# A decoder layer on eight cores: joint maxima of two banks, FFN steps moved to GpSimd and ScalarE, a new order of work

## The edit

Banks p10 and p11 become the two halves of one PSUM tensor of 1,024 columns with one pair of semaphores, and one maxima operation reads both. Items 0 to 2 sum and centre x2 on GpSimd and shift it on ScalarE; item 3 stays on VectorE. VectorE writes var + EPS and (var + EPS) EPS^2 side by side, and one power operation with the exponents -0.5 and 0.5 gives both numbers that took two steps. The factor of gate and up is multiplied into hidden where gate and up meet, so that the later factor operation on VectorE (hfac) is gone. The list of the order is written anew; it has 13 warm matmuls at the start where there were 10, and 9 near the end where there were 12. The order's text is cut below to its first and last lines.

```diff
+ELSEWHERE = {"km": (1, 2, 3), "qm": (1, 2, 3), "x2": (0, 1, 2), "centre": (0, 1, 2), "shift": (0, 1, 2), "square": (0, 1, 2, 3)}
...
-warm.0 warm.0.1 warm.0.2 fill.0.3 const.0 const.0.1 fill.0.1 sstats.0 warm.0.3 spow.0 z.0 warm.0.4 hmask.0 warm.0.5
-sbase.0 const.0.2 aconst.0 warm.0.6 sstats.1 sbase.0.1 zT.0 warm.0.7 xn.0 fill.0 fill.0.2 spow.1 warm.0.8 kp.0 qp.0
-km.0 aconst.0.1 v.0 s2m.0.1 s1m.0 qc.0 warm.0.9 s1.0 vtake.0 s2m.0 sbase.1 s2m.0.2 s1.0.1 qm.0 kc.0 ctx.0 ctx.0.1
...
-warm.1.1 square.1 xqT.2 xqtake.2 warm.1.2 gate.2 gated.1 great.3 hinv.0 inv.3 fprod.1 fprod.2 fprod.3 shift.3 relu.2
-warm.1.3 warm.1.4 square.2 xqT.3 up.2 hfac.0 xqtake.3 hmax.1 gated.2 hmax.2 hshift.0 hgreat.1 hgreat.2 hinv.1 hinv.2
-warm.1.5 gate.3 hT.0 hfac.1 up.3 warm.1.6 relu.3 square.3 warm.1.7 gated.3 hfac.2 hmax.3 htake.0 dn.0 warm.1.8
-hshift.1 hT.1 warm.1.9 hgreat.3 y.0 hshift.2 htake.1 hinv.3 hfac.3 hshift.3 warm.1.10 hT.2 dn.1 y.1 hT.3 warm.1.11
-htake.2 htake.3 dn.2 dn.3 store.0 store.1 y.2 store.2 y.3 store.3
...
+const.0 const.0.1 fill.0 const.0.2 aconst.0 sstats.0 warm.0 aconst.0.2 warm.0.1 warm.0.2 warm.0.3 warm.0.4 fill.0.1
+spow.0 z.0 warm.0.5 warm.0.6 aconst.0.1 warm.0.7 zT.0 sbase.0 hmask.0 warm.0.8 s2m.0 sbase.0.1 fill.0.2 sbase.0.2
+xn.0 kp.0 km.0 qp.0 s2m.0.1 qc.0 s1m.0 fill.0.3 sstats.1 spow.1 sbase.1 ctx.0 sbase.1.1 ctx.0.1 warm.0.9 kc.0 s1.0
+v.0 vtake.0 s1.0.1 warm.0.10 s2m.0.2 qm.0 s2.0.1 s2.0 s2.0.2 smax.0 z.1 warm.0.11 warm.0.12 sneg.0.1 zT.1 sneg.0
+xn.1 s1m.1 sneg.0.2 sexp.0 sexp.0.2 kp.1 qp.1 kc.1 km.1 qc.1 sexp.0.1 qm.1 wsum.0 s2m.0.3 qm.2 qm.3 km.2 wcross.0
...
+square.1 cnorm.3 xqT.2 up.1 warm.1.2 hgreat.0 xqtake.2 x2.3 gate.2 warm.1.3 relu.2 square.2 warm.1.4 fstats.3
+centre.3 fpow.3 hinv.0 fmax.3 great.3 inv.3 shift.3 gated.1 hmax.1 fprod.3 xqT.3 xqtake.3 up.2 gated.2 hgreat.1
+hmax.2 hinv.1 hgreat.2 hshift.0 gate.3 relu.3 square.3 up.3 gated.3 hinv.2 hT.0 warm.1.5 warm.1.6 warm.1.7 warm.1.8
+htake.0 dn.0 hmax.3 y.0 hshift.1 hshift.2 hgreat.3 hinv.3 hshift.3 hT.1 hT.2 htake.1 store.0 dn.1 hT.3 htake.2
+htake.3 y.1 store.1 dn.2 y.2 store.2 dn.3 y.3 store.3
 """
 
...
-LAST_FILLS = {(B - 2, "hT"): ["b"], (B - 1, "gate"): ["p10"], (B - 1, "up"): ["p11"], (B - 1, "hT"): ["p20"],
+LAST_FILLS = {(B - 2, "hT"): ["b"], (B - 1, "gate"): ["p1"], (B - 1, "up"): ["p1h"], (B - 1, "hT"): ["p20"],
               (B - 1, "dn"): ["p21"]}
 
...
+        both = stack.enter_context(nc.psum_tensor("bank_both", [128, 1024], F32))
         bank = {n: stack.enter_context(nc.psum_tensor(f"bank_{n}", [128, 512], F32))
-                for n in ("p10", "p11", "p20", "p21", "pv", "a", "b", "c")}
+                for n in ("p20", "p21", "pv", "a", "b", "c")}
+        bank |= {"p1": both[:, 0:512], "p1h": both[:, 512:1024]}
...
+            def x2_sum(g, i):
+                if not elsewhere("x2", g):
+                    return
+                pool.wait_ge(taken["b"], nth("b", "cOT", 0, g) + 1)
+                G.tensor_tensor(x2[:, g, :], c_o[:, g, :], x1[:, g, :], ALU.add).then_inc(signal_of("x2", g), 1)
+
+            def centre(g, i):
+                if not elsewhere("centre", g):
+                    return
+                pool.wait_ge(f_stats, N_FSTATS * g + 2)
+                G.tensor_scalar(xc[:, g, :], x2[:, g, :], f_mv[:, g, 0:1], 1.0, ALU.subtract, ALU.mult)\
+                    .then_inc(signal_of("centre", g), 1)
 
...
 
             def fpow(g, i):
 
+                if g == 0:
+                    pool.wait_ge(halves_set, 2)
                 pool.wait_ge(f_stats, N_FSTATS * (g + 1))
-                G.tensor_tensor(f_rstd[:, g, :], f_var[:, g, :], minus_half[:, 0:1], ALU.pow).then_inc(f_powed, 1)
-                pool.wait_ge(f_powed, N_FPOWS * g + 1)
-                G.tensor_scalar(f_small[:, g, 2:3], f_var[:, g, :], f_rstd[:, g, :], EPS, ALU.mult, ALU.mult)\
-                    .then_inc(f_powed, 1)
+                G.tensor_tensor(f_powers[:, g, :], f_var[:, g, :], halves[:], ALU.pow).then_inc(f_powed, 1)
 
...
+            def shift(g, i):
+                if not elsewhere("shift", g):
+                    return
+                act.wait_ge(f_factor, g + 1)
+                act.wait_ge(*of("centre", g))
+                nc.scalar.activation(xr[:, g, :], xc[:, g, :], ACT.Identity, bias=ROUND, scale=f_small[:, g, 1:2])\
+                    .then_inc(signal_of("shift", g), 1)
...
-                for name in ("p10", "p11"):
-                    free(name, "c1", two, g)
+                free("p1", "c1", two, g)
                 for j in range(HPC):
                     for odd in range(2):
                         h = HEADS[2 * two + odd][j]
-                        last = mm(bank[f"p1{odd}"][:, j * S:(j + 1) * S], c_q[half(h), g, h // 2, :],
+                        last = mm(bank["p1h" if odd else "p1"][:, j * S:(j + 1) * S], c_q[half(h), g, h // 2, :],
                                   c_k[half(h), h // 2, g * S:(g + 1) * S], start=True, stop=True,
                                   skip_group_check=True)
-                        if j == HPC - 1:
-                            last.then_inc(filled[f"p1{odd}"], 1)
...
             def up(g, i):
                 free(bank_of("up", g), "up", 0, g)
+                if g == LAST:
+                    pe.wait_ge(taken["p1"], nth("p1", "gate", 0, g))
                 pe.wait_ge(taken["a"], nth("a", "xqT", 0, g) + 1)
...
             def fstats(g, i):
-                dve.wait_ge(c_summed, g + 1)
+                dve.wait_ge(*of("x2", g))
                 moments(g, x2, f_bn, f_mv, f_var, f_stats, N_FSTATS)
+                V.tensor_scalar(f_var[:, g, 1:2], f_mv[:, g, 1:2], EPS, EPS * EPS, ALU.add, ALU.mult)\
+                    .then_inc(f_stats, 1)
...
-                name = f"p1{i}"
-                dve.wait_ge(filled[name], nth(name, "s1m", 0, g) + 1)
-                V.tensor_reduce(s_neg[:, g, i * 2 * HPC:(i + 1) * 2 * HPC],
-                                bank[name][:].rearrange("p (j k) -> p j k", k=NEAR),
-                                AX.X, ALU.max, negate=True).then_inc(taken[name], 1)
-
-            def maxima(g, i):
-                name = f"p1{i % 2}"
-                dve.wait_ge(filled[name], nth(name, "c1", i // 2, g) + 1)
-                V.tensor_reduce(c_neg[:, g, i * HPC:(i + 1) * HPC],
-                                bank[name][:].rearrange("p (j k) -> p j k", j=HPC),
-                                AX.X, ALU.max, negate=True).then_inc(taken[name], 1)
+                dve.wait_ge(filled["p1"], nth("p1", "s1m", 0, g) + 1)
+                V.tensor_reduce(s_neg[:, g, :], both[:].rearrange("p (j k) -> p j k", k=NEAR),
+                                AX.X, ALU.max, negate=True).then_inc(taken["p1"], 1)
+
+            def maxima(g, two):
+                dve.wait_ge(filled["p1"], nth("p1", "c1", two, g) + 1)
+                V.tensor_reduce(c_neg[:, g, two * 2 * HPC:(two + 1) * 2 * HPC],
+                                both[:].rearrange("p (j k) -> p j k", j=2 * HPC),
+                                AX.X, ALU.max, negate=True).then_inc(taken["p1"], 1)
...
-                dve.wait_ge(h_squared, g + 1)
+                if elsewhere("square", g):
+                    dve.wait_ge(*of("square", g))
+                else:
+                    dve.wait_ge(taken[bank_of("gate", g)], nth(bank_of("gate", g), "gate", 0, g) + 1)
+                dve.wait_ge(f_scaled, N_FSCALED * (g + 1))
                 dve.wait_ge(filled[bank_of("up", g)], nth(bank_of("up", g), "up", 0, g) + 1)
-                V.tensor_tensor(hidden[:, g, :], hidden[:, g, :], bank[bank_of("up", g)][:], ALU.mult)\
+                V.scalar_tensor_tensor(out=hidden[:, g, :], in0=hidden[:, g, :], scalar=f_small[:, g, 5:6],
+                                       in1=bank[bank_of("up", g)][:], op0=ALU.mult, op1=ALU.mult)\
...
-                dve.wait_ge(f_scaled, N_FSCALED * (g + 1))
-                V.tensor_scalar(h_small[:, g, 1:2], h_small[:, g, 0:1], f_small[:, g, 5:6], wc[:, 3:4],
+                V.tensor_scalar(h_small[:, g, 1:2], h_small[:, g, 0:1], 1.0 / 127.0, wc[:, 3:4],
                                 ALU.mult, ALU.max).then_inc(h_great, 1)
 
             def h_inverted(g, i):
                 dve.wait_ge(h_great, g + 1)
                 V.reciprocal(h_small[:, g, 2:3], h_small[:, g, 1:2]).then_inc(h_inverse, 1)
 
-            def h_factored(g, i):
-                dve.wait_ge(h_inverse, g + 1)
-                V.tensor_scalar(h_small[:, g, 3:4], h_small[:, g, 2:3], f_small[:, g, 5:6], 127.0, ALU.mult, ALU.mult)\
-                    .then_inc(h_factor, 1)
-
             def h_shift(g, i):
                 if g != LAST:
                     return
-                dve.wait_ge(h_factor, g + 1)
-                V.tensor_scalar(hidden[:, g, :], hidden[:, g, :], h_small[:, g, 3:4], ROUND, ALU.mult, ALU.add)\
+                dve.wait_ge(h_inverse, g + 1)
+                V.tensor_scalar(hidden[:, g, :], hidden[:, g, :], h_small[:, g, 2:3], ROUND, ALU.mult, ALU.add)\
```

(67 more changed lines are left out.)

119 lines of the change are left out of this document (74 added, 45 removed).

## The computation

```python
def _layernorm(x, axis=-1, eps=1e-05):
    m = jnp.mean(x, axis=axis, keepdims=True)
    v = jnp.var(x, axis=axis, keepdims=True)
    return (x - m) / jnp.sqrt(v + eps)
...
# self-attention: an own norm with gamma and beta, q, k, v = W_qkv xn,
# mask = (col <= row) & (col >= row - 32), softmax, W_out, and its input added
x = x + _L0_attn_ref(_layernorm(x, axis=-1), ...)
# cross-attention: q is the normed x, keys and values are ctx_1024; every pair is seen (128 tokens)
x = x + _L0_xattn_ref(_layernorm(x, axis=-1), ctx_1024, ctx_1024)
x = x + _L0_ffn_ref(_layernorm(x, axis=-1), w_gate, w_up, w_down)
...
def act_quant(x):
    scale = 127.0 / jnp.clip(jnp.max(jnp.abs(x), axis=-1, keepdims=True), EPS, None)
    q = jnp.clip(jnp.round(x * scale), -128.0, 127.0) / scale
...
def weight_quant(w):
    scale = 1.0 / jnp.clip(jnp.mean(jnp.abs(w)), EPS, None)
    q = jnp.clip(jnp.round(w * scale), -1.0, 1.0) / scale
...
g = bitlinear(x, w_gate)
u = bitlinear(x, w_up)
h = jnp.square(jax.nn.relu(g)) * u
return bitlinear(h, w_down)
```

## Where the time went without the edit

| what | value |
|---|---|
| time, 3 runs | 71.18 us median, 69.98 to 71.34 |
| the profiled execution's own time | 69.78 us |
| its span, slowest core (core 0) | 68.1 us |
| spans of the cores | 68.1, 65.6, 65.9, 66.0, 65.9, 66.4, 65.9, 68.0 us |
| busy share of core 0 | PE 86%, VectorE 69%, ScalarE 65%, GpSimd 54% |
| granted TensorE clock of core 0, 10 to 15 us, by the microsecond | 1.00, 0.62, 0.50, 0.50, 0.68 |
| VectorE busy on core 0, 39.3 to 48, 48 to 56, 56 to 62 us | 8.42 of 8.7, 7.61 of 8, 5.83 of 6 us |
| PE busy on core 0, 30 to 39.3, 48 to 56, 56 to 62 us | 9.30 of 9.3, 6.76 of 8, 3.94 of 6 us |
| maxima of first cross scores, VectorE, 128x512 (L1002) | 16 of 683 ns |
| shift of x, VectorE, 128x128 (L1069) | 4 of 277 ns |
| 128x128 elementwise on GpSimd (L402, L451) | 453 and 428 ns |
| power step, then factor, on GpSimd, last item (L476, L478) | 56.25 to 56.80, 56.90 to 57.16 us |
| factor of h on VectorE, last item (L1098) | 62.97 to 63.19 us |

### Its profile

One profiled execution on the slowest core, in us unless ns is written; L12 is line 12 of the kernel. 1 busy time (PEld: TensorE's weight loads), 2 busy tenths in 40 slices (PEclk: granted clock), 3 DMA queues, 4 the chain that ended last, 5 costly groups with the idle time before them and its releaser, 6 DMA issues.

```text
span 68.1 us, 2565 instructions; the slowest of 8 cores (65.6 to 68.1 us)
## 1 busy us (share of the span) xinstructions
PE 58.5 (86%) x1012; PEld 36.4 (53%) x1012; DVE 47.1 (69%) x149; ACT 44.3 (65%) x94; POOL 36.6 (54%) x83
## 2 busy tenths in 40 slices
PE   1996589999999999999999999999987694679930
PEld 0324245576666676585777767676654331246610
DVE  2420899806433268578796789999999999999640
ACT  5409216566347355669979999988598376799520
POOL 5697199479999704583396280298083207710000
PEclk9999998569999999999999999999999999999999
DMA  0749871355025520000000000000000000000112
GB/s 0 154 112 227 286 262 48 93 76 61 1 64 87 64 35 0 10 0 5 10 10 0 0 10 0 0 0 10 0 0 0 0 10 0 0 0 0 39 55 61
DMA packets 2955, 3.04 MB, mean 45 GB/s; under 512 B 256, under 2 KB 2688, under 8 KB 2944
## 3 DMA queue, kind: packets, MB, share of 16 engines
q1 hardware_dynamic: 2944, 2.89, 18.8%
HBM read 1.84 MB, written 0.26 MB: 31 GB/s over the span
## 4 chain that ended last, share of the span: by engine, by line
PE 53%; DVE 27%; DMA 8%; issue 5%; ACT 2%; SPq 1%; DVEq 0%
DVE c_neg L1002 9%; DMA x_in<-in_x 8%; PE bank_pv L789 7%; PE bank_p L757 7%; PE bank_p L712 4%; PE bank_p L678 3%; PE bank_p L698 3%; PE bank_c L757 2%; PE bank_b L801 2%; PE bank_b L857 2%; PE bank_b L829 2%; PE bank_a L900 2%; PE bank_p L682 2%; PE bank_a L829 2%; DVE c_o L1013 2%
## 5 line engine op out<-in xcount | busy, mean ns | idle before, releaser
L1002 DVE TENSOR_REDUCE c_neg<-bank_p 128x4 bf16<-128x512 f32 x16 | 10.5, 683 | 0.1
L575 ACT ACTIVATE c_exp<-bank_p 128x512 f32<-128x512 f32 x16 | 8.9, 594 | 1.1 <-PE bank_p L757 0.7
L812 PE MATMUL bank_pv<-zeros 128*128 128x512 bf16 x22 | 8.0, 459 | 1.4 <-DVE zeros L925 1.4
L995 DVE TENSOR_REDUCE s_neg<-bank_p 128x8 bf16<-128x512 f32 x8 | 5.2, 686 | 4.3 <-PE bank_p L678 4.3
L575 ACT ACTIVATE s_exp<-bank_p 128x512 f32<-128x512 f32 x11 | 6.5, 600 | 2.0 <-PE bank_p L757 2.0
L712 PE MATMUL bank_p<-s_qm,s_k 32*32 32x256 f32 (+1 forms) x88 | 6.1, 354 | 0.0
L757 PE MATMUL bank_p<-ident_b,c_neg 128*128 128x128 bf16 x64 | 6.0, 221 | 0.0
L476 POOL TENSOR_TENSOR f_rstd<-f_var,minus_half 128x1 f32<-128x1 f32 x4 | 2.3, 576 | 5.8 <-DVE f_var L956 5.8
L678 PE MATMUL bank_p<-s_km,s_q 32*32 32x256 f32 x96 | 5.4, 383 | 0.0
L789 PE MATMUL bank_pv<-c_exp,c_v 128*18 128x128 f32 x128 | 4.9, 276 | 0.4 <-ACT c_exp L575 0.4
L698 PE MATMUL bank_p<-strip,ident_b 32*32 32x512 bf16 x44 | 4.6, 383 | 0.4 <-ACT strip L512 0.4
(11 more groups left out here) (158 smaller groups left out, 164.7 us busy)
## 6 DMA issues: line engine op xcount, KB each, us to landing
w<-in_w_second SPq DMA_DIRECT2D x1, 832.0 KB, 8.0
c_k<-c_kparts SPq DMA_DIRECT2D x12, 64.0 KB
c_kT<-in_ctx_t SPq DMA_DIRECT2D x1, 256.0 KB, 6.0
c_kn<-in_ctx_k SPq DMA_DIRECT2D x1, 256.0 KB, 8.3
out<-y_out SPq DMA_DIRECT2D x4, 64.0 KB, 1.6
w<-in_w_first SPq DMA_DIRECT2D x1, 193.0 KB, 3.7
x_in<-in_x SPq DMA_DIRECT2D x1, 192.0 KB, 5.2
x_in<-in_x SPq DMA_DIRECT2D x1, 64.0 KB, 1.7
```

The source lines that it names most:

```text
L575: nc.scalar.activation(exp[:, g % 2, i, :], bank[name][:], ACT.Exp, scale=SCALE)\
L812: mm(bank["pv"][:], zeros[:, 0:128], zeros[:], start=True, stop=True, skip_group_check=True)
L995: V.tensor_reduce(s_neg[:, g, i * 2 * HPC:(i + 1) * 2 * HPC], bank[name][:].rearrange("p (j k) -> p j k", k=NEAR), AX.X, ALU.max, negate=T ...
L1002: V.tensor_reduce(c_neg[:, g, i * HPC:(i + 1) * HPC], bank[name][:].rearrange("p (j k) -> p j k", j=HPC), AX.X, ALU.max, negate=True).then ...
```

## Timing with the edit

The kernel now needs 5.4% more time.

The changed kernel took 74.05 us (median of 4 runs, 73.75 to 76.01), the kernel before 70.78 us on the same chip (4 runs, 69.98 to 71.34). The ratio is 1.054, 95% interval 1.040 to 1.067; it compares only the fast executions, 73.75, 74.35 and 73.75 us against 69.98 and 70.37, where one that lies over 1.5% above the fastest of its kernel counts as slow. The profiled execution took 73.75 us.

A forecast was written before the change was run, and what follows sets the result against it. Bounds named: VectorE's order early, then clock loss on cores 0 and 7, and the VectorE chain from 39 to 58 us. 71.18 less 2.0 for the clock and 1.2 for relief gave 68.0; predicted 68.1 us, range 66.2 to 70.2.

The forecast's parts named there:

- The first keys are masked ahead of the second input's statistics: In the opening: the first keys' mask fits into VectorE's idle 2.55 us, and near scores can start over 1 us sooner.
- the normalisation's move: In the opening: the second group's normalisation goes behind the first near maxima, named among longer latencies without its own size.
- half the relief: On the VectorE chain: half of the relief counted as gain against longer latencies and handovers, 1.2 us net.
- The clock would hold: In the opening: added warm matmuls fill TensorE's idle time, most cores keep their clock, about 2.0 us off the slowest.
- The terms as written: VectorE chain: moved operations 1.8 us, factors 0.8, maxima 0.5, power step 0.3, link 0.22; added variances cost 0.4.
- Joint maxima save 0.08 us a pair: On the VectorE chain: six merged pairs of maxima save some 0.08 us each, 0.5 us.
- The wait for both halves: At the exponentials: they wait for both halves of a pair, whose maxima took 1.25 us together; no separate cost given.
- The way to slower: Early clock loss survives, another falls in the FFN stage, latencies eat the relief: near 72.8 us; over 2% slower 0.07.

## Review

### Why the prediction was wrong

Forecast was 68.1 us, 66.2 to 70.2, with 0.77 on faster; measured were 74.05 us, 4.0 to 6.7% slower than before. **The main cause is the new order of the steps.** The kernel before, run with the new list and none of the new operations, took 76.2 us where it took 71.3 with its own list. The turn of item 3's queries, the end of the stage that TensorE bounds, shows where the changed kernel loses: it starts at 42.46 us before, at 44.31 changed and at 44.63 with the new list alone, but at 42.51 with the changed operations in the old list (the maxima left in two halves). That last kernel was no faster as a whole, 73.98 us, but it lost its time behind the queries (22.44 us from there to y, the last output, against 20.81 before), where the changed kernel gains (20.27). So neither half of the change paid when it was run without the other, and what the changed kernel itself lost came with the list. The loss has two parts of about 2 us each in the profiled spans: 68.1 us before is about 65.9 of a core with its full clock plus 2.2 for a loss of clock at 11 us; 72.0 after is 67.7 plus 4.3 for a start at 1.2 GHz until 17 us.

1. *The first keys are masked ahead of the second input's statistics, and near scores start over 1 us sooner.* Right in itself: the mask starts at 6.40 us, and near scores at 7.15 rather than 7.96 to 8.77 us. But the forecast gave this step no cost of its own, and the chain that counts is that of the second group (items 1 to 3, normalised and projected together). Its statistics now stand behind the first mask (7.01 us rather than 6.14) and its normalisation behind the first near maxima (10.06 rather than 8.41 us); in the list its transposes on TensorE stand behind a subtraction and its copy of the keys behind exponentials on ScalarE. The mask of item 1's keys starts 1.76 us later and item 3's queries 1.85 us later. The forecast named the normalisation's move and let it vanish in a lump of half the relief; it should have been a term of its own. Undoing single places did not help: with normalisation alone put ahead of the maxima on VectorE the transposes came at 11.59 us, no sooner than the 11.27 of the changed kernel, and with the old opening up to the projection the keys' copy still waited until 13.37 us, 1.46 us behind the end of its projection.

2. *The clock would hold, worth 2.0 us on the slowest core.* Wrong, and the costliest step. The loss at 11 us was gone from all eight cores of the profiled execution, but three of them never left 1.2 GHz before about 17 us, although TensorE was busy throughout: 512-column matmuls took 0.61 us there and 0.38 on the others, and their spans are 72.0, 71.7 and 71.6 against 66.9 to 68.0 us. The forecast took warm matmuls by their number, 13 for 10; by the first near scores both openings have run ten, and the three added ones come behind, at 8.75 and 9.83 us. In the new opening narrow mask fills and short products also stand between the warm ones; that these are what holds the clock down was not measured. Six more warm matmuls, four of them ahead of the near scores, took all such late starts away in the profiled execution; that kernel's runs took 71.87, 71.89, 73.38 and 74.49 us. Five kernels had the new opening and no warm matmul added, and the profiled execution of each had at least one core held at 1.2 GHz until about 17 us, 15 of 40 in all; of the four kernels with the old opening 2 of 32 cores were held so and 6 lost clock at 9 to 12 us. The kernel before is a lottery too: its runs ranged from 67.85 to 72.20 us, and in the one of 67.85 all eight cores spanned 65.4 to 66.1 us.

3. *Half of VectorE's relief, 1.2 us net, would come off the end.* Mis-sized: from the queries of item 3 to the last y the changed kernel needs 20.27 us where the one before needed 20.81, a gain of 0.54. The terms as written also add up to 3.2 us (1.8, 0.8, 0.5, 0.3 and 0.22, less 0.4), and half of that is 1.6, not 1.2. With the sum, centring and shift put back on VectorE, that stretch took 21.99 us, so they give 1.7 us in this order, a late loss of clock avoided among them. In the old order the changed operations gave nothing, and the stretch took 22.44 us: GpSimd centred in 0.72 us rather than the 0.45 taken from other operations of that size, VectorE waited 1.41 us for one of them, and the clock fell late, from 53 us on; what each of these is worth was not measured. What the moves earn hangs on the order they are given.

4. *Joint maxima save 0.08 us a pair.* The size of the operation was right: sixteen of 512 columns kept VectorE busy for 10.5 us and eight joint ones for 9.8, 0.09 us a pair. The wait for both halves was named but not priced. In the old list, joining them was nearly the only edit in a kernel that took 73.41 us beside 71.77 (ratio 1.017 to 1.037), and its cores with a full clock went from 65.6 to 66.4 us up to 67.7 to 68.6. In the new list it is hidden: split again, the kernel took 73.97 us and its cores stayed at 67.6 to 68.4.

5. *The way to slower* was named as a clock loss early and a second one in the FFN stage, near 72.8 us, with a chance of 0.07. The first half came in a worse form, a start that never came off the low clock. The second did not come in the profiled execution, although three warm matmuls were gone; in the run of 76.01 us, which has no trace, one core spanned 74.3 us at a mean clock of 0.977, so there it may have.

What stays open is which steps of the list hold the delay, and why the late start takes some cores and not others in the same execution. Most of the delay is there early: on a core with its full clock (core 7 after the change, core 1 before) the queries of items 0 to 3 are turned at 28.47, 34.58, 39.68 and 44.31 us after the change and at 27.89, 33.07, 37.93 and 42.46 before, which is 0.58, 1.51, 1.75 and 1.85 us later. The Trainium skill, "TensorE: Matmul & The Clock Gate", section "What's actually happening", says that the warm-up is run-variable, depending on the phase at which the kernel starts. The two groups of cores in one execution fit that; no run here sets the phase.

### What to carry to other kernels

When a change rewrites the order of work, follow the second item's chain through every engine before counting what the first item gains: one step moved ahead on one engine is worth only what the in-order queues of the others let through, and a new list can cost more (2.2 us at the queries of item 3 when it was run alone here) than the operations it was written for bring (0.5 us behind them). With several cores the slowest one sets the time, so ask of an opening not how a good core runs but whether any core can miss the full clock, and test that with a few added warm matmuls, whose place in the list is to be looked at and not their number alone. Work moved to another engine should be priced by that very operation, and with what stands ahead of it in that engine's queue.

### What the runs showed of the hardware that was not expected

- The record of the granted clock says 1.00 for a core that has not yet left 1.2 GHz: on core 2 after the change it reads 1.00 from 1 to 17 us, while 512-column matmuls took 0.61 us (0.38 on core 0). A clock that starts low is read from durations.
- TensorE can be busy without a break for over ten microseconds and stay at the low level (core 2 after the change, busy for 12.00 of 12 us between 4 and 16 us, with 512-column matmuls at 0.61 us).
- On GpSimd, subtracting a column and multiplying by 1.0 took 0.72 us for 128x128, with the column from memory, and an affine of the same size with two such columns 0.45 us.
- On GpSimd, powers of two columns took 0.71 us where one took 0.56: one step, but not at the old step's price.
